# Third layer of a six-layer graph network: q and k biased in place in PSUM, some attention blocks split by VectorE, engine orders replanned

## The diff under test

The bias of q and k is added in PSUM, in place; ScalarE rounds the high part from there, and VectorE subtracts it there for the low part (ql, kl, as in layer 5). The GpSimd steps qw and kw are gone, and with them the wait of kb for qw. The PSUM banks of q and k are given on only after ql and kl. Two steps are new on VectorE: dh takes the place of a ph, and dl of a pl. The schedule gives dh 11 blocks of layer 2 and 4 of layer 5, dl 4 blocks of layer 2 and 1 of layer 5, out of 24 blocks in each layer. The lists of all five engines are in a new order, and TensorE's steps have other PSUM banks. Two parts of VectorE's list stand for the lists here.

```diff
     "vector": (
...
-        "hsb.1.3 cc.1.3 cb.1.3 ma1.2.0 xu.1.2 ca.1.3 x0.2.2 xa.2.2 Tl.2.1 ma0.2.0 qb.2.1 xu.1.3 x0.2.3 xa.2.3 kb.2.1 "
-        "Tl.2.2 vl.2.1 qb.2.2 ma0.2.1 vl.2.0 kb.2.2 wl.11.0 ma1.2.1 vl.2.2 Tl.2.3 pr1.2.0 pn1.2.0 pr0.2.0 pn0.2.0 "
...
+        "dg.1.3 ql.2.0 hsb.1.3 kl.2.0 cc.1.3 ma1.2.0 cb.1.3 xu.1.2 ca.1.3 x0.2.2 xa.2.2 Tl.2.1 ma0.2.0 vl.2.0 qb.2.1 "
+        "xu.1.3 dh02.2.0 x0.2.3 ql.2.1 kb.2.1 dh00.2.0 xa.2.3 Tl.2.2 kl.2.1 vl.2.1 ma0.2.1 qb.2.2 wl.11.0 ql.2.2 "
...
     if base in ("q", "k"):
-        return base + ("b" if s == 2 else "l")
+        return base + "l"
...
+        def made(kind, s, p):
+
+            on_vector = {"pl": "dl", "ph": "dh"}[kind[:2]] + kind[2:]
+            kind = on_vector if (on_vector, s, p) in nth else kind
+            return done[kind[:2]], nth[kind, s, p]
+
+        def part_of(t, j, c, k):
+            return t[:, j, c, k, :, :].rearrange("p r i -> p (r i)")
+
+        def scores_of(j, c):
+            return scores[:, j, R * c:R * c + R, :].rearrange("p r i -> p (r i)")
...
-                elif kind in ("qw", "kw"):
-                    gp.wait_ge(done[kind[0] + "h"], nth[kind[0] + "h", s, p])
-                    k = int(kind == "kw")
-                    last = nc.gpsimd.tensor_tensor(p_lo[:, p, k, :], flat2(work[:, p, :, :]), p_hi[:, p, k, :],
-                                                   ALU.subtract)
-                    last.then_inc(done[kind], 1)
...
-                    last = lo_part(p_lo[:, p, k, :], of(kind[0], s, p)[:, 0:J * D], p_hi[:, p, k, :], PROJ)
+                    last = lo_part(p_lo[:, p, k, :], of(kind[0], s, p)[:, 0:J * D], p_hi[:, p, k, :],
+                                   1.0 if s == 2 else PROJ)
...
-                    if k:
-                        v.wait_ge(done["qw"], nth["qw", s, p])
+                    in_psum = of(kind[0], s, p)[:, 0:J * D].rearrange("p (c n) -> p c n", c=C)
                     last = nc.vector.scalar_tensor_tensor(
-                        out=flat2(work[:, p, :, :]).rearrange("p (c n) -> p c n", c=C),
-                        in0=of(kind[0], s, p)[:, 0:J * D].rearrange("p (c n) -> p c n", c=C), scalar=PROJ,
+                        out=in_psum, in0=in_psum, scalar=PROJ,
                         in1=b_qk[:, k, :].unsqueeze(2).to_broadcast([P, C, J * P]), op0=ALU.mult, op1=ALU.add)
...
+                elif base == "dh":
+
+                    c = int(digits[1])
+                    v.wait_ge(done["ex"], nth[f"ex{digits}", s, p])
+                    if (s, p) != (2, 0):
+                        v.wait_ge(turned[j][c], turn(*before(s, p)))
+                    last = nc.vector.tensor_copy(part_of(er, j, c, 0), scores_of(j, c))
+                    last.then_inc(done["dh"], 1)
+                elif base == "dl":
+
+                    c = int(digits[1])
+                    v.wait_ge(*made(f"ph{digits}", s, p))
+                    last = nc.vector.tensor_tensor(part_of(er, j, c, 1), scores_of(j, c), part_of(er, j, c, 0),
+                                                   ALU.subtract)
+                    last.then_inc(done["dl"], 1)
...
-                    last = hi_part(p_hi[:, p, int(kind == "kh"), :], flat2(work[:, p, :, :]), 1.0)
+                    last = hi_part(p_hi[:, p, int(kind == "kh"), :], of(kind[0], s, p)[:, 0:J * D], 1.0)
...
-                    for lo in ("qw", "kw") if s == 2 else ("ql", "kl"):
+                    for lo in ("ql", "kl"):
```

More of the change, by code:

```diff
@@ L185 @@
 STEPS = {engine: parse(text) for engine, text in SCHEDULE.items()}
-BY_GRAPH = ("sc", "ma", "sn", "ab", "ex", "ph", "pl", "pv", "pr", "pf", "pn", "OT", "Oh", "Ol", "wo", "wf")
+BY_GRAPH = ("sc", "ma", "sn", "ab", "ex", "ph", "pl", "dh", "dl", "pv", "pr", "pf", "pn", "OT", "Oh", "Ol", "wo", "wf")
 def signal_of(kind):
@@ L400, in _ @@
                     j, c = int(kind[2]), int(kind[3])
-                    sp.wait_ge(done["ph"], nth[f"ph{j}{c}", s, p])
-                    sp.wait_ge(done["pl"], nth[f"pl{j}{c}", s, p])
+                    sp.wait_ge(*made(f"ph{j}{c}", s, p))
+                    sp.wait_ge(*made(f"pl{j}{c}", s, p))
                     if (s, p) != (2, 0):
@@ L543, in _ @@
                     j, c = int(kind[2]), int(kind[3])
-                    gp.wait_ge(done["ph"], nth[f"ph{j}{c}", s, p])
+                    gp.wait_ge(*made(f"ph{j}{c}", s, p))
                     last = nc.gpsimd.tensor_tensor(er[:, j, c, 1, :, :], scores[:, j, R * c:R * c + R, :],
@@ L737, in _ @@
                         for c in range(C):
-                            v.wait_ge(done["ph"], nth[f"ph{j}{c}", *before(s, p)])
-                            v.wait_ge(done["pl"], nth[f"pl{j}{c}", *before(s, p)])
+                            v.wait_ge(*made(f"ph{j}{c}", *before(s, p)))
+                            v.wait_ge(*made(f"pl{j}{c}", *before(s, p)))
                     mask = s_bias if s == 2 else adj_s
```

## What the kernel has to compute

```python
q = _split_heads(input_graph @ Wq + bq)
k = _split_heads(input_graph @ Wk + bk)
v = _split_heads(input_graph @ Wv + bv)
scores = jnp.einsum('bhqd,bhkd->bhqk', q, k) / jnp.sqrt(jnp.asarray(HD, input_graph.dtype))
adj_e = adj[:, None, :, :]
scores = scores + beta * adj_e
scores = jnp.where(adj_e > 0, scores, jnp.asarray(-9000000000000000.0, scores.dtype))
probs = jax.nn.softmax(scores, axis=-1)
out = jnp.einsum('bhqk,bhkd->bhqd', probs, v)
```

## Baseline

| what | value |
|---|---|
| time, median of 3 runs | 370.29 us (368.19 to 370.33) |
| the profiled execution's own time | 370.07 us |
| its span on the slowest core | 368.3 us |
| spans of the eight cores | 363.5 to 368.3 us |
| mean granted TensorE clock of the cores | 0.971 to 0.986 |
| TensorE (PE) busy | 333.6 us, 91% |
| VectorE (DVE) busy | 276.0 us, 75% |
| ScalarE (ACT) busy | 266.7 us, 72% |
| GpSimd (POOL) busy | 243.5 us, 66% |

### Profiler output for the unedited kernel

How to read it: one execution, slowest core, us unless ns; L and a number is a source line. 1 busy time by engine, 2 the same in 40 slices (tenths; PEclk the granted TensorE clock), 3 DMA queues, 4 the chain that set the end, 5 groups by cost and what they waited for, 6 DMA issues and landing times.

```text
span 368.3 us, 9137 instructions; the slowest of 8 cores (363.5 to 368.3 us)
## 1 busy us (share of the span) xinstructions
PE 333.6 (91%) x3440; PEld 247.9 (67%) x3440; DVE 276.0 (75%) x911; ACT 266.7 (72%) x585; POOL 243.5 (66%) x285
## 2 busy tenths in 40 slices
PE   0799999999989889886999999999999699899696
PEld 0666666666648567675778878887787468576474
DVE  4647779796676786885695765486678889999964
ACT  3577666777543699999888575766957599999950
POOL 5314946727998979997989453152657688998740
PEclk9999999999999999997999999999999879999699
DMA  7932235221001004474879202502100002959894
GB/s 202 263 128 66 67 106 196 64 82 70 2 0 66 2 2 87 87 117 79 114 148 201 30 1 66 159 14 67 49 17 2 1 2 41 126 107 129 153 155 159
DMA packets 57500, 31.53 MB, mean 86 GB/s; under 512 B 51696, under 2 KB 54000, under 8 KB 57456
## 3 DMA queue, kind: packets, MB, share of 16 engines
q1 hardware_dynamic: 55440, 23.68, 31.7%
q10 hardware_dynamic: 2016, 7.28, 6.7%
HBM read 16.79 MB, written 1.57 MB: 50 GB/s over the span
## 4 chain that ended last, share of the span: by engine, by line
PE 48%; ACT 19%; POOL 14%; DVE 8%; DMA 5%; issue 4%; SPq 1%; POOLq 0%; DVEq 0%; ACTq 0%
PE psum L968 15%; PE psum L970 15%; PE psum L969 15%; ACT scores L924 8%; ACT er L801 3%; PE psum L996 3%; DMA eT<-er 3%; ACT work L812 2%; DMA stage_w<-weights 2%; POOL work L487 2%; POOL work L481 2%; ACT p_hi L801 2%; POOL er L545 2%; POOL p_lo L521 2%; POOL p_lo L539 1%
## 5 line engine op out<-in xcount | busy, mean ns | idle before, releaser
L968 PE MATMUL psum<-w_hi,hT_hi 128*128 128x384 f16 x264 | 88.2, 334 | 1.2 <-DVE max_h L745 1.1
L969 PE MATMUL psum<-w_lo,hT_hi 128*128 128x384 f16 x264 | 88.1, 334 | 0.0
L970 PE MATMUL psum<-w_hi,hT_lo 128*128 128x384 f16 x264 | 88.0, 333 | 0.0
L968 PE MATMUL psum<-hT_hi,w_hi 128*128 128x256 f16 x288 | 79.6, 277 | 2.5 <-DVE hT_lo L596 1.5
L969 PE MATMUL psum<-hT_lo,w_hi 128*128 128x256 f16 x288 | 79.5, 276 | 0.0
L970 PE MATMUL psum<-hT_hi,w_lo 128*128 128x256 f16 x288 | 79.5, 276 | 0.0
L545 POOL TENSOR_TENSOR er<-scores,er 128x512 f16<-128x512 f32 x48 | 56.1, 1186 | 7.2 <-ACT er L801 7.2
L924 ACT ACTIVATE scores<-scores,max_h 128x128 f32<-128x128 f32 x192 | 59.4, 391 | 0.2
L539 POOL TENSOR_TENSOR p_lo<-work,p_hi 128x768 f16<-128x768 f32 x24 | 40.5, 1691 | 26.0 <-ACT p_hi L801 26.0
L616 DVE SCALAR_TENSOR_TENSOR work<-psum,row 128x768 f32<-128x768 f32 x36 | 34.2, 951 | 11.7 <-PE psum L970 9.7
L801 ACT ACTIVATE p_hi<-work 128x768 f16<-128x768 f32 x32 | 26.9, 841 | 21.0 <-DVE work L616 14.1
(11 more groups left out here) (123 smaller groups left out, 873.9 us busy)
## 6 DMA issues: line engine op xcount, KB each, us to landing
stage_w<-weights ACTq DMA_DIRECT2D x10, 576.0 KB, 4.4
stage_w<-weights SPq DMA_DIRECT2D x9, 576.0 KB, 5.0
x_cur<-x SPq DMA_DIRECT2D x4, 384.0 KB, 5.5
out<-work SPq DMA_DIRECT2D x8, 192.0 KB, 1.9
row<-rows SPq DMA_DIRECT2D x1, 960.0 KB, 8.4
eT<-er SPq DMA_TRANSPOSE x48, 3.4
row<-rows SPq DMA_DIRECT2D x1, 576.0 KB, 11.7
row<-rows ACTq DMA_DIRECT2D x1, 576.0 KB, 5.5
```

The source lines that it names most:

```text
L968: nc.tensor.matmul(dst, lhs[0], rhs[0], start=first, stop=False)
L969: nc.tensor.matmul(dst, lhs[0], rhs[1], start=False, stop=False)
L970: return nc.tensor.matmul(dst, lhs[1], rhs[0], start=False, stop=last)
```

## Timing with the edit

New time over old: 1.0101, so slower.

| | kernel before | changed kernel |
|---|---|---|
| time, median of 5 runs | 370.15 us (368.19 to 370.33) | 373.24 us (372.11 to 374.56) |
| ratio to the kernel before, 95% interval | 1 | 1.0101 (1.0075 to 1.0127) |
| span of the profiled execution, slowest core | 368.3 us (core 7) | 370.4 us (core 3) |
| spans of the eight cores | 363.5 to 368.3 us | 364.2 to 370.4 us |

The kernel became slower by 1.0%, where 1.1% faster was forecast. The first view is the busy time by window of the slowest core of the changed kernel: busy us and instructions of PE, PEld, DVE, ACT and POOL, then granted clock, DMA share and GB/s.

A forecast was written before the change was run, and what follows sets the result against it. From 120 to 180 us no engine alone sets the pace; TensorE's idle 8.8 us can be won. Gains 2.5 + 1.0 + 1.5 = 5.0 us, less 1.0 us for VectorE's delays, net -4.0: 366.3 us, range 360 to 373.

The forecast's parts named there:

- the price of the replanned orders: End of the kernel, replanned with only five moved passes: counted as zero.
- half of a 2.1 us wait: On the path that sets the end, TensorE's 2.1 us wait for the last transposes shrinks by half, 1.0 us won.
- half of a clock loss: Granted clock 0.83 from 160 to 180 us loses about 2.9 us; half comes back, 1.5 us won.
- The wait of 2.5 us for GpSimd's low parts of q and k: On the path that sets the end, TensorE's wait for GpSimd's low parts goes, 2.5 us won.
- The gain of 5.0 us in the sum: Three gains, 2.5 + 1.0 + 1.5 us; 1.0 us for VectorE's delayed other work leaves net -4.0 us.
- The shorter path of q and k: Serial path from finished q and k to the scores: about 3.5 us shorter per pair, passes overlapping across engines.
- VectorE as the new limiter: 120 to 180 us: nearly full VectorE holds up low parts and maxima, window grows about 5 us; slower by over 1%: 0.17.
- 57 us of work from 120 to 180 us: VectorE's estimated busy time in the 60 us window: 44.8 + 7.7 + 4.5 us.
- a high part: VectorE's pass for 512 elements, estimated at 0.64 us from its 0.96 us for 768; about 9.6 us for fifteen.

## Afterwards

### Why the prediction was wrong

The forecast was 366.3 us, 4.0 us faster; measured were 373.24 us against 370.15, ratio 1.0101.

The step that failed is the price of the replanned orders. The prediction let the transposes of the score blocks only gain, counting half of a 2.1 us wait and half of a clock loss as won, and put the replanning at zero at the end of the kernel and at nothing elsewhere. It priced the arithmetic that moved and passed over two tokens that moved with it. The new order of ScalarE's list issues two loads of 576 KB, the rows for layer 4 and a block of weights, 0.5 us apart among the last transposes of layer 2; before, two weight loads stood about 10 us apart there. On the slowest core TensorE's wait for transposes, 2.1 us before, became 8.6 us in place of the 1 us counted on. **The main cause of the slowdown is this pair of loads**: with the rows alone loaded some 25 us later and nothing else changed, the kernel took 368.8 us against 371.13 us of the kernel before on the same chip, ratio 0.9938 in place of 1.0101, a difference of 1.6%. With the weight load alone moved the ratio was 0.9994, with both moved 0.9935. With the rows replaced by a plain load of the same size at the same place it was 1.0138, so it is the two loads together at that moment in the new order, and not that the rows are read from one place for all partitions.

The way from the loads to the end is seen in the trace. On the slowest core, against that of the kernel before, SyncE's issuing instruction of a transpose takes up to 6.8 us in place of 1.2 to 1.8, a transpose lands after 13.5 us in place of at most 4.8, and the second load after 13.0 us in place of about 5. From the last scores to the last transpose the changed kernel takes 23.1 us in place of 16.1 (difference of medians over the cores). From 195 to 225 us TensorE waits 2.3 to 6.3 us for them, depending on the core, where the kernel before waits for none, and on six of eight cores the granted clock of 200 to 225 us is 0.86 or 0.87 in place of 1.00: the products right behind the wait run at the 1.2 GHz level. With the rows moved nearly all of it goes: TensorE waits at most 0.7 us and the clock is 1.00 on all cores.

The Trainium skill says in "DMA: Bandwidth & Descriptors", section "Issuing engines are not separate DMA queues", that DMAs started by different engines run on the same 16 DMA engines and interleave. The trace agrees: loads on ScalarE's queue stretch transposes on SyncE's, to 13.5 us on the slowest core.

Point by point:

- The wait of 2.5 us for GpSimd's low parts of q and k was to go. It went, and the last scores of layer 2 start at 179.3 us in place of 181.9 (medians over the cores). This 2.6 us was real and was more than lost in the 23.1 us behind it.
- The wait of TensorE for transposes near 170 us was to shrink by half. It did on most cores, from a median of 1.4 us to 0.6 us (140 to 190 us), but the slowest core has 3.3 us there, and the larger wait came 35 us later.
- The lower clock from 160 to 180 us was to come half back. On the slowest core it rose from 0.83 to 0.91, and six of the eight cores have 1.00 there; a new loss of clock stands at 200 to 225 us.
- The gain of 5.0 us in the sum, 4.0 us net, was too large. With the rows out of the way the kernel is 0.6% faster than before, about 2.3 us. The mean span over the cores falls by 3.5 us there, that of the slowest core by 2.4 us. In its profiled execution the slowest core is the only one that still waits 2.9 us for transposes near 170 us, at a clock of 0.91 from 160 to 180 us; the others wait at most 1.2 us. So the trace points to the wait that was to shrink by half and on one core did not; no run removes it.
- The shorter path of q and k is no gain by itself. With the bias in PSUM and VectorE's low parts alone, under the old banks and with places in VectorE's list chosen by hand, the kernel took 384.41 us, ratio 1.0361: TensorE waited 9.5 us for those low parts to free PSUM banks. The prediction did not count this longer hold of the banks; under the changed kernel's banks no such wait is seen from 120 to 232 us.
- VectorE as the new limiter, the strongest way to the other side, would have ended near 375 us, close to the measured time, but it is not the cause: its work from 120 to 180 us is the same, 54.1 us, in the kernel with the rows moved. Estimated was 57 us of work from 120 to 180 us, measured 53.8 on the slowest core; a high part cost 0.46 us there and not 0.64.

What stays open is why this pair is slow and another is not. Two weight loads put together in the kernel before, ahead of most of the last transposes, cost nothing (ratio 1.0010), though an issue was blocked for up to 4.7 us. The second of them landed in 5.3 to 7.4 us, the changed kernel's mostly in 13. The traces show one difference: on all eight cores of the changed kernel a transpose is issued between the two loads, and on the slowest core this transpose and the second load both end at about 206 us; in the kernel before with its loads together no transpose is issued between them on any core. No run changes this alone, so it is not shown to be the reason. Nor was the q and k handling tried with other places or banks in the old order.

### What to carry to other kernels

When a schedule is planned anew, read what moved among the DMA issues as carefully as what moved among the arithmetic: find the transfer that the next product waits for, and list what else is in flight then. A large prefetch that can wait belongs behind that transfer; here one load issued 25 us later was worth 1.6%, though two loads together in the old order cost nothing (ratio 1.0010), so it has to be measured. And an operand that is worked on in PSUM keeps its banks, so a shorter path to the operand must be weighed with the next user of the banks.

### What the runs showed of the hardware

- Two loads of 576 KB, issued by ScalarE 0.5 us apart among SyncE's transposes, blocked SyncE's issuing instruction of one transpose for 6.8 us on the slowest core, 4.2 to 8.9 us over the cores (7.0 us on the slowest core with a plain load in place of the rows). Either load alone beside them left it at about 2.0 us on the slowest core.
- Cores with the same program differ. On two of the changed kernel's eight the second load landed in 6.4 and 8.5 us, on the other six in 12.8 to 14.1 us; TensorE waited 2.3 and 2.8 us on the two, 5.1 to 6.3 us on the six.
- VectorE writes the biased q or k back to PSUM in 956 ns, as fast as to SBUF before (951 ns). Its conversion of 128x512 fp32 values to fp16 took 463 ns in the mean, its subtraction of the same size 683 ns; GpSimd's subtraction took 1,198 ns.
